# Decoder layer on one core: TensorE's order in and behind the cross-attention rearranged, with idle transposes in its waits

## The diff under test

TensorE's order in an attention step was: scores, values, inverse sums, ranks, turned rows, probabilities turned, output product, router. It becomes: scores, output product, turned rows, values, inverse sums, router, ranks, probabilities turned. The loop has 16 steps where it had 18; what the last two did is written out behind it, and the work of the last pieces is interleaved with the shared expert's products in another order. VectorE, ScalarE and GpSimd follow with orders of their own, and some groups get other banks. For the last three pieces VectorE computes two small terms of the norm that GpSimd computed. SyncE looks up the rows of two blocks ahead of its wait for the sorted rows, where it looked up six. `keep_busy` makes TensorE transpose the identity into a bank that nobody reads then: 3 times ahead of each turned query but the first, 13 times behind the first scores, 22 times ahead of the experts and 40 times behind them. The core of the diff (the list `GROUPS` in the new order with its banks, and ScalarE's own order, are left out):

```diff
@@ -444,10 +456,10 @@
...
             sp.wait_ge(*READ[("tables", 0)])
-            first = [rows_at(b) for b in range(IN_SLOTS)]
+            first = {b: rows_at(b) for b in range(2)}
             sp.wait_ge(sorted_written, 16 * TT * TOP)
             for b in range(IN_SLOTS):
-                load_rows(b, first[b])
+                load_rows(b, first[b] if b < 2 else rows_at(b))
...
@@ -571,9 +583,14 @@
...
+            def keep_busy(where, n):
+                for k in range(n):
+                    tr(where[:, 0:P], ident[:, :], ident[:, :])
             for i in range(PR):
+                acquire(pe, ("qT", i))
+                if i > 0:
+                    keep_busy(ps(("qT", i)), 3)
                 pe.wait_ge(qrot_ready, i + 1)
-                acquire(pe, ("qT", i))
...
@@ -657,39 +674,55 @@
...
+            def scores_of(s):
...
+                complete(ins, ("S", s))
+            def turned_probs(b):
+                for g in range(KC):
+                    u = KC * b + g
+                    acquire(pe, ("T", u))
+                    pe.wait_ge(probs_ready, b + 1)
+                    for k in range(4):
+                        ins = tr(ps(("T", u))[:, k * P:(k + 1) * P],
+                                 probs[b % 2][:, (KC * k + g) * P:(KC * k + g + 1) * P], ident[:, :])
+                    complete(ins, ("T", u))
+            for s in range(B):
+                scores_of(s)
+                if s == 0:
+                    acquire(pe, ("T", 0))
+                    keep_busy(ps(("T", 0)), 13)
+                for i in due("y", s):
+                    projected(i)
+                for i in due("turned", s):
+                    turned(i)
                 if s >= PV_LAG:
                     values(s - PV_LAG)
                 for tile in due("spread", s):
                     spread_inverse(tile)
+                for i in due("scored", s):
+                    scored(i)
                 for i in due("ranked", s):
                     ranked(i)
-                for i in due("turned", s):
-                    turned(i)
-                if 0 <= s - T_LAG < B:
-                    for g in range(KC):
-                        u = KC * (s - T_LAG) + g
-                        acquire(pe, ("T", u))
-                        pe.wait_ge(probs_ready, s - T_LAG + 1)
-                        for k in range(4):
-                            ins = tr(ps(("T", u))[:, k * P:(k + 1) * P],
-                                     probs[(s - T_LAG) % 2][:, (KC * k + g) * P:(KC * k + g + 1) * P], ident[:, :])
-                        complete(ins, ("T", u))
-                for i in due("y", s):
-                    projected(i)
-                for i in due("scored", s):
-                    scored(i)
+                if s >= T_LAG:
+                    turned_probs(s - T_LAG)
+            values(B - 2)
+            turned_probs(B - 1)
+            spread_inverse(6)
+            values(B - 1)
+            ranked(3)
+            turned(4)
+            spread_inverse(7)
+            scored(4)
+            projected(5)
+            projected(6)
...
@@ -720,23 +753,21 @@
...
-            spread_inverse(7)
-            projected(6)
             shared_up(0, ("g",))
+            ranked(4)
+            shared_up(0, ("u",))
             turned(5)
-            ranked(4)
+            shared_up(1, ("g",))
             scored(5)
-            shared_up(0, ("u",))
             turned(6)
+            shared_up(1, ("u",))
+            scored(6)
             ranked(5)
-            scored(6)
-            shared_up(1, ("g",))
+            shared_up(2, ("g",))
             ranked(6)
-            shared_up(1, ("u",))
             tile_counts()
-            shared_up(2), shared_up(3, ("g",))
+            shared_up(2, ("u",)), shared_up(3)
             tables()
-            shared_up(3, ("u",))
             for i in range(PR):
                 shared_down(i)
@@ -795,6 +826,7 @@
...
                 pe.wait_ge(*READ[key])
+            keep_busy(bank[7], 22)
             w = {0: find_weights(0)}
...
@@ -808,6 +840,7 @@
...
 
+            keep_busy(bank[2], 40)
             for t in range(TT):
...
@@ -941,6 +974,11 @@
...
                     dve.wait_ge(bias_added, PR)
                 add_stats(("y", i), PIECES[i], mv_ready)
+                if i >= VE_BY_DVE:
+                    sl = tiles_of_piece(i)
+                    dve.wait_ge(mv_ready, TT + end_of_piece(i))
+                    v.tensor_scalar(ve[:, 0, sl], mv[:, sl, 1], LN_EPS, None, ALU.add)
...
@@ -986,38 +1024,43 @@
...
                 for tile in due("spread", s):
                     divided(tile)
+                for i in due("y", s):
+                    add_y(i)
                 for tile in due("inverse", s):
                     inverse(tile)
                 for i in due("norm", s):
                     norm_h(i)
-                for i in due("y", s):
-                    add_y(i)
                 for i in due("place", s):
-                    place_rows(i), sum_weights(i)
+                    sum_weights(i), place_rows(i)
                 for i in due("scored", s):
                     route(i)
+            divided(6)
+            norm_h(4)
+            inverse(7)
+            sum_weights(3), place_rows(3)
             divided(7)
+            route(4)
+            add_y(5)
+            sum_weights(4), place_rows(4)
             add_y(6)
             norm_h(5)
-            place_rows(4), sum_weights(4)
             norm_h(6)
             route(5)
...
@@ -1044,8 +1087,6 @@
...
-
-            shared_mul(0)
             link(v.tensor_scalar(own_count[:, :], own_count[:, :], float(-HT), 0.0, ALU.add, ALU.max))
             link(v.tensor_tensor(overlap[:, :], tile_id[:, :], own_base[:, :], ALU.subtract))
@@ -1055,7 +1096,7 @@
...
             ins.then_inc(table_ready, 1)
-            shared_mul(1)
+            shared_mul(0), shared_mul(1)
...
@@ -1356,9 +1412,12 @@
...
             def gains(i):
                 sl, n = tiles_of_piece(i), len(PIECES[i])
-                pool.wait_ge(mv_ready, TT + end_of_piece(i))
-                g.tensor_scalar(ve[:, 0, sl], mv[:, sl, 1], LN_EPS, None, ALU.add)
-                link(g.tensor_scalar(ve[:, 1, sl], mv[:, sl, 1], 1 + RMS_EPS, RMS_EPS * LN_EPS, ALU.mult, ALU.add))
+                if i >= VE_BY_DVE:
+                    pool.wait_ge(ve_ready, i - VE_BY_DVE + 1)
+                else:
+                    pool.wait_ge(mv_ready, TT + end_of_piece(i))
+                    g.tensor_scalar(ve[:, 0, sl], mv[:, sl, 1], LN_EPS, None, ALU.add)
+                    link(g.tensor_scalar(ve[:, 1, sl], mv[:, sl, 1], 1 + RMS_EPS, RMS_EPS * LN_EPS, ALU.mult, ALU.add))
                 g.tensor_tensor(scales[:, :, sl], ve[:, :, sl], neghalf[:, 0:2 * n].rearrange("p (k t) -> p k t", k=2), ALU.pow)\
...
@@ -1393,8 +1452,11 @@
...
-            send_rows(2, 3, 4), send_rows(3, 0, 4)
-            factors(5), factors(6)
+            send_rows(2, 3, 4), send_rows(3, 0, 2)
+            factors(5)
+            send_rows(3, 2, 3)
+            factors(6)
+            send_rows(3, 3, 4)
             for i in (4, 5, 6):
                 send_rows(i, 0, 4)
```

More of the change, by code:

```diff
@@ L254, in decoder_layer @@
         late_sum_ready = sem("late_sum_ready")
+        ve_ready = sem("ve_ready")
         sum_ready, sum_read, y_used, final_stats = sem("sum_ready"), sem("sum_read"), sem("y_used"), sem("final_stats")
@@ L298, in decoder_layer @@
         T_LAG, PV_LAG = 1, 2
+        VE_BY_DVE = 4
         STEPS = B + PV_LAG
@@ L309, in decoder_layer @@
         idle_sum = lambda s: 6 + (s - 4) // 2 % 2
-        for s in range(STEPS):
-            if s < B:
-                group(("S", s), "V", 0, RT)
+        for s in range(B):
+            group(("S", s), "V", 0, RT)
+            for i in due("y", s):
+                group(("y", i), "V", 4)
+            for i in due("turned", s):
+                group(("hT", i), "A", idle_sum(s))
             if s > PV_LAG and s % 2 == 1:
@@ L326, in decoder_layer @@
-            for i in due("scored", s):
[L327 to L332, removed]
+        for u in range(KC * (B - 1), KC * B):
+            group(("T", u), "A", 4 + u % 2)
+        group(("inv", 6), "V", 6)
+        group(("O", 7), "A", 0)
+        group(("rank", 3), "A", 5)
+        group(("hT", 4), "A", 3)
+        group(("inv", 7), "V", 2)
+        group(("r", 4), "A", 4)
@@ L333, in decoder_layer @@
+        group(("y", 5), "V", 7)
+        group(("y", 6), "V", 6)
+        group(("g", 0), None, 0)
         group(("rank", 4), "A", 5)
+        group(("u", 0), None, 1)
+        group(("hT", 5), "A", 3)
+        group(("g", 1), None, 2)
         group(("r", 5), "A", 4)
-        group(("u", 0), None, 1)
-        group(("hT", 6), "A", 6)
+        group(("hT", 6), "A", 3)
+        group(("u", 1), None, 7)
+        group(("r", 6), "A", 4)
         group(("rank", 5), "A", 5)
-        group(("r", 6), "A", 4)
@@ L339, in decoder_layer @@
-        group(("g", 1), "A", 2)
+        group(("g", 2), None, 6)
```

(94 more changed lines are left out.)

9 lines of the change are left out of this document (4 added, 5 removed).

## The program it belongs to

```python
# x: (16, 64, 256); 32 heads of 8; 32 experts, 4 for each token
kvt = cumsum((x @ Wk.T) * (x @ Wv.T), over a sequence) * 0.25
x = layernorm(x + (x @ Wq.T * kvt) @ Wo.T)        # linear attention
# cross-attention with a context of 64 rows per sequence
q, k = rope(x @ Wq), rope(ctx @ Wk);  v = ctx @ Wv
w = softmax(q @ k.T / sqrt(8))                     # per head and sequence, 64 x 64
x = layernorm(x + (w @ v) @ Wout + bout)
# experts
h = rmsnorm(x) * norm_w
scores = softmax(h @ router_w.T)                   # 1024 tokens x 32 experts
topk_w, topk_ids = top_k(scores, 4);  topk_w /= topk_w.sum()
xs = h[tokens sorted by expert]
ys = (silu(xs @ w1_gate[e]) * (xs @ w1_up[e])) @ w2[e]
routed = sum over the 4 of ys * topk_w
shared = (silu(h @ sg) * (h @ su)) @ sd
out = layernorm(x + x + routed + shared)
```

## Where the time went without the edit

| what | value |
|---|---|
| time, median of 3 runs | 302.54 us (301.14 to 305.76) |
| the profiled execution: its time, its span | 302.26 us, 300.5 us |
| mean granted TensorE clock | 0.941 |
| busy: TensorE, VectorE, GpSimd, ScalarE | 252.7, 182.5, 130.9, 123.4 us |
| chain that ended last: TensorE, VectorE, issue | 59%, 23%, 6% |
| attention's scores, first to last step | about 65 to 132 us |
| expert blocks | about 178 to 268 us |

### One profiled run, no edit

How to read it: one execution, slowest core, us unless ns; L and a number is a source line. 1 busy time by engine, 2 the same in 40 slices (tenths; PEclk the granted TensorE clock), 3 DMA queues, 4 the chain that set the end, 5 groups by cost and what they waited for, 6 DMA issues and landing times.

```text
span 300.5 us, 7217 instructions
## 1 busy us (share of the span) xinstructions
PE 252.7 (84%) x2702; PEld 175.7 (58%) x2702; DVE 182.5 (61%) x475; ACT 123.4 (41%) x271; POOL 130.9 (44%) x194
## 2 busy tenths in 40 slices
PE   4799998958999898998787979999999999960940
PEld 4655477837788787776543655666666556530520
DVE  1599458656687889994557422544444777750790
ACT  2412259674655665875243222333333333300041
POOL 8900003571000217777567300555555555552690
PEclk9999999995899999999799998999999999995795
DMA  7999996600000002259512143354444443104941
GB/s 220 336 342 348 350 212 113 205 1 2 2 4 2 2 4 73 91 151 308 159 55 89 70 114 100 110 158 132 132 123 134 134 131 108 45 2 135 349 163 53
DMA packets 37410, 39.54 MB, mean 132 GB/s; under 512 B 5076, under 2 KB 35200, under 8 KB 37377
## 3 DMA queue, kind: packets, MB, share of 16 engines
q1 hardware_dynamic: 33536, 30.66, 35.9%
q0 software_dynamic: 3840, 8.43, 8.0%
HBM read 27.49 MB, written 13.68 MB: 137 GB/s over the span
## 4 chain that ended last, share of the span: by engine, by line
PE 59%; DVE 23%; issue 6%; DMA 4%; ACT 2%; SPq 2%; POOL 1%; DVEq 0%; POOLq 0%
PE psum L770 14%; PE psum L788 6%; PE psum L700 4%; PE psum L523 4%; DVE negmax L993 4%; PE psum L752 4%; DVE region_w L997 3%; PE psum L668 3%; PE psum L571 2%; PE psum L597 2%; PE psum L686 2%; PE psum L720 2%; DMA region_q<-in_ctx_dram 2%; PE psum L650 2%; PE psum L780 2%
## 5 line engine op out<-in xcount | busy, mean ns | idle before, releaser
L1406 POOL DMA_INDIRECT routed_rows<-region_w,dest x48 | 47.9, 998 | 56.0 <-DVE region_w L1095 48.6
L770 PE MATMUL psum<-big,region_o 128*64 x192 | 48.2, 396 | 0.4 <-ACT region_o L1271 0.4
L1376 POOL DMA_INDIRECT sorted_rows<-region_v,row_i x32 | 31.7, 989 | 10.1 <-issue 7.2
L770 PEld LDWEIGHTS psum<-big,region_o 128*64 128x64 f32 x192 | 25.0, 140 | 15.6 <-issue 5.6
L1271 ACT ACTIVATE region_o<-psum,nw 128x256 f32<-128x256 f32 x48 | 20.0, 470 | 33.4 <-PE psum L752 33.4
L1083 DVE TENSOR_TENSOR region_w<-psum,region_w 128x256 f32<-128x256 f32 x24 | 10.2, 424 | 38.7 <-ACT region_w L1276 38.7
L772 PE MATMUL psum<-big,region_o 128*64 128x256 f32 x128 | 32.7, 401 | 0.0
L1140 ACT ACTIVATE region_w<-psum 128x512 f32<-128x512 f32 x35 | 19.4, 599 | 17.7 <-PE psum L686 14.8
L788 PE MATMUL psum<-big,region_o 128*64 x96 | 24.9, 382 | 1.3 <-DVE region_o L1086 1.2
L993 DVE TENSOR_REDUCE negmax<-psum 128x16 f32<-128x1024 f32 x16 | 19.5, 1216 | 10.4 <-PE psum L668 10.4
L1172 ACT ACTIVATE res<-res,shift,scales 128x256 f32<-128x256 f32 x24 | 13.7, 593 | 24.6 <-DVE shift L921 24.5
(11 more groups left out here) (206 smaller groups left out, 592.4 us busy)
## 6 DMA issues: line engine op xcount, KB each, us to landing
big<-in_L_ffn_w_dram SPq DMA_DIRECT2D x3, 2560.0 KB, 20.1
region_q<-sorted_rows SPq DMA_DIRECT2D x64, 64.5 KB
big<-routed_rows SPq DMA_DIRECT2D x8, 512.0 KB, 7.7
big<-in_L_ffn_w_dram SPq DMA_DIRECT2D x3, 768.0 KB, 8.1
sorted_rows<-fill SPq DMA_DIRECT2D x1, 2064.0 KB, 26.4
region_q<-sorted_rows SPq DMA_DIRECT2D x16, 129.0 KB
big<-in_L_ffn_w_dram SPq DMA_DIRECT2D x3, 512.0 KB, 5.4
res<-in_x_dram SPq DMA_DIRECT2D x2, 512.0 KB, 4.7
```

The source lines that it names most:

```text
L770: mm(gu[0:HT, n * GU:(n + 1) * GU], xT_b[:, c, n * P:n * P + HT], big[:, c * GU:][:, bass.ds(at[n], GU)], start=(c == 0), stop=(c == KC - ...
L1376: g.indirect_dma_start(sorted_rows[:, :], bass.IndirectOffsetOnAxis(ap=row_i[:, t, k:k + 1], axis=0), send[:, t, k, :], None).then_inc(sor ...
L1406: g.indirect_dma_start(routed_rows[:, :], bass.IndirectOffsetOnAxis(ap=dest[:, slot, n:n + 1], axis=0), y_e[slot][:, n, :], None, bounds_c ...
```

## On the chip

Run time went up by 1.0%.

The changed kernel took 303.00 us (median of 19 runs, 300.11 to 305.76), the kernel before 302.43 us (19 runs, 297.53 to 305.76). The ratio is 1.0105, with a 95% interval of 1.0072 to 1.0137; 2.5% faster was forecast. This ratio, like those of the experiments, leaves out a kernel's runs that took over 1.5% more than its fastest one, which by that rule is 10 of the 19 before and 2 of the 19 after, so it says 1.0% slower where the medians of all runs say 0.2%. Both say that the forecast gain did not come. The profiled execution took 303.85 us with a span of 302.1 us, and the mean granted clock was 0.948 (before 302.26, 300.5 and 0.941).

A forecast was written before the change was run, and what follows sets the result against it. TensorE was taken to set the pace around the change, alternating with VectorE in attention's steps. The sum was 302.5 - 2.0 - 1.5 - 3.5 - 0.5 = 295.0 us, range 290.5 to 300.0.

The forecast's parts named there:

- Idle transposes keep the clock up in attention's first steps: First attention steps: filling TensorE's waits behind the first scores and for rotated queries keeps the clock up; 2.0 us gained.
- The new order in attention's steps: Attention's steps: moving router, output product and turned rows forward fills TensorE's waits of 2.9 and 2.0 us; 1.5 us gained.
- Behind attention the new order recovers 3.5 of 7.8 idle us: From 134 to 178 us: other work fills waits for the shared products' buffers and router's round trips; 3.5 us gained.
- The idle transposes ahead of the experts: Start of the experts: 22 transposes cost about 2.4 us and win back about as much through the clock; counted 0.
- The forty at the end: Final sums: forty transposes of some 4.4 us may or may not hold the clock; 0.5 us counted of about 1.2.
- The way to end slower: At attention and ahead of the experts: idle transposes delay ready work without clock gain; about 306.5 us, slower given 0.03.

## Review

### Why the prediction was wrong

The forecast was 295.0 us, 2.5% faster; the kernel took 303.00 us where it had taken 302.43, and the ratio came out at 1.0105 (interval 1.0072 to 1.0137).

**The main cause.** Between the last scores of attention and the first expert block the kernel lost 8.4 us (48.16 us became 56.53), more than the 4.9 us that attention gained. Two gaps on TensorE, each followed by a stretch of half clock, made most of it:

- A stop of 1.55 us at 135 us with no semaphore to wait for, and the lower clock level from about 137.6 to 144.5 us. Issuing one load of expert weights 12 us later, and changing nothing else, took away the stop, kept the clock at 1.00, and shortened the way from the last scores to the tile counts by 4.3 us (31.03 became 26.68). The kernel took 298.35 us, 0.9853 (0.9809 to 0.9897) of the time before.
- A wait of 5.74 us at 156.4 us for VectorE's first product of gate and up, which the change had moved behind a chain of small table steps; the lower level from about 158 to 168.4 us followed. Filling that wait with 50 idle transposes, without shortening it, cut the stretch from the tile counts to the first down product by 3.1 us; moving the product back to the middle of the chain cut it by 3.0 us, of which 1.5 are the shorter wait. The kernels took 301.01 and 300.37 us, both 1.001 of the time before (0.9966 to 1.0061 and 0.9958 to 1.0065).

The waiting instruction of the second gap, in the timeline of the kernel after:

```profile
162.15 3.78 PE L733 MATMUL psum<-xT,su_s 128*128 128x512 f32 x4 [5.74 <-DVE region_w L1068]
...
168.76 1.88 PE L733 MATMUL psum<-xT,su_s 128*128 128x512 f32 x4
```

Four matmuls of the same shape take 3.78 us in the low stretch and 1.88 behind it.

How long each stretch took, in us, one execution of each kernel; every row but the first is the changed kernel with the one edit named:

| kernel | first to last scores | to the first shared product | to the tile counts | to the first down product | to the first expert block | to the first final sum |
|---|---|---|---|---|---|---|
| before | 65.17 | 17.89 | 11.36 | 10.16 | 8.75 | 99.41 |
| changed, as it is | 60.24 | 17.52 | 13.51 | 15.03 | 10.47 | 97.55 |
| one weight load later | 60.25 | 14.14 | 12.54 | 14.23 | 10.48 | 97.47 |
| no early idle transposes | 62.43 | 14.16 | 12.53 | 14.91 | 10.48 | 97.45 |
| no idle transposes at all | 62.49 | 14.15 | 12.55 | 14.84 | 8.83 | 98.74 |
| long wait filled | 60.22 | 17.13 | 12.54 | 11.96 | 10.47 | 97.37 |
| VectorE's product moved back | 60.24 | 17.22 | 12.54 | 12.01 | 10.47 | 97.70 |

The three kernels without the stop agree on 14.15 us from the last scores to the first shared product, within 0.01, and the kernels with it take 17.1 to 17.5. So the 8.4 us lost divide, as an estimate from these rows, into 4.3 for the stop and the low clock behind it, 3.0 for the move of VectorE's product with its low clock, and 1.7 for the idle transposes ahead of the experts, less 0.7 that the order gains.

Point by point:

- **Idle transposes keep the clock up in attention's first steps: 2.0 us. Right.** From 65 to 75 us the clock was 1.00 where it had been 0.60, eight transposes took 1.06 us where they took 1.94, and the fifth scores started 2.3 us earlier (78.21 against 80.50 us). With the 22 early ones taken out again, attention took 2.2 us more. Missed was what the same transposes do 60 us later: without them there was no stop near 135 us, from the first scores to the tile counts it took 89.1 us against 91.3, and the kernel took 302.16 us, 0.9986 of the time before (0.9954 to 1.0018).
- **The new order in attention's steps: 1.5 us. Right in kind, too low.** From the first to the last scores it took 65.17 us before and 62.43 or 62.49 with the new order without early idle transposes: 2.7 us.
- **Behind attention the new order recovers 3.5 of 7.8 idle us. This is the step that failed.** I read idle time as a stock that a better order draws down, and took the clock of 0.96 there as given. From the last scores to the first down product the time did not fall by 3.5 us: it rose by 6.7, from 39.41 to 46.06 us. The order made one gap of 5.7 us out of smaller waits, and two low stretches came where there had been one short one. In the prediction the move of VectorE's first product behind the table chain did not appear at all, though it stands in the diff. With both gaps cured, the new order would take some 38.7 us there (an estimate: 14.15, 12.54 and 12.01 us of the table), 0.7 us less than before; so the term was also too large without the gaps, as far as these three stretches do not depend on each other. Putting the shared products back among the ranks as well did not help (304.15 us, 1.0116, 1.0008 to 1.0224, few runs): the wait for VectorE fell to 2.0 us and others of 2.5 and 1.2 us rose.
- **The idle transposes ahead of the experts: zero. Right within half a microsecond.** From the first down product to the first block it took 10.47 us, and 8.83 with no idle transposes, so 1.6 us were paid; from the first block to the first final sum 97.55 us against 98.74, so 1.2 came back, with the clock at 1.00 from 178 to 184 us against 0.72 before. The 2.4 us for 22 of them, said to be the pace of eight in 1.09 us, are not that row's pace, which gives 3.0; the forty at the end took 4.58 us, which is 2.5 for 22.
- **The forty at the end: 0.5 us. Nothing.** They ran from 269.99 to 274.57 us, TensorE then idled for 4.5 us, and the clock was 0.50 again when the first sums came. The end took 22.99 us, and 22.98 before.
- **The way to end slower** was named as idle transposes that delay ready work with no clock for it. The slowdown came, but not that way: those in attention and ahead of the experts held the clock where they stood, and the loss arose between them.

**What the stop is.** The records point to TensorE's own instructions, arriving late behind the weight load. Both the load and the early idle transposes are needed: with either taken away there was no stop, in one profiled execution each (in two kernels for the transposes). The same group of products was cut in two in each of the four kernels that have both the 22 early idle transposes and the load in its early place (stops of 1.6, 1.7, 1.8 and 2.3 us), each time behind the 3777th instruction of TensorE that the trace records. The traces also record packets of 16 KB of a kind "instruction" on a DMA queue of their own; in the kernel after 17 of them start between 90 and 273 us, on average one for 256 of TensorE's recorded instructions. The last such packet ahead of the 3778th instruction:

| kernel | packet, from and to | 3778th instruction | us from the packet's end |
|---|---|---|---|
| changed, as it is | 134.28 to 135.17 | 136.72, behind the stop | 1.55 |
| long wait filled | 134.27 to 135.19 | 136.55, behind the stop | 1.36 |
| VectorE's product moved back | 135.02 to 135.92 | 137.44, behind the stop | 1.52 |
| shared products put back | 135.11 to 136.02 | 137.41, behind the stop | 1.39 |
| one weight load later | 132.18 to 133.30 | 135.51, no stop | 2.21 |
| no early idle transposes | 138.69 to 139.57 | 141.57, no stop | 2.00 |
| no idle transposes at all | 137.52 to 138.54 | 140.52, no stop | 1.98 |

So where TensorE stopped, it went on 1.4 to 1.6 us after the packet had landed, and where it did not, the packet had been there for 2.0 to 2.2 us. With the load in its early place the packet came 10.0 us after the one ahead of it (from 124.29 to 134.28), and 7.5 us after it with the load later (from 124.67 to 132.18). Without the early idle transposes the packet came as late behind the load (8.9 us after its issue, 8.4 in the kernel after), but 22 transposes fewer stand ahead, so that the 3778th instruction is a later piece of the work, which was not due yet. The Trainium skill, "Runtime: NRT & Kernel Launch", section "Instruction fetch mechanics", says that the sequencer fetches its instructions by its own DMA queue in blocks of 256, and calls the cost of crossing a block "mostly hidden". The trace here agrees with the queue and the 256, and differs in that 1.55 us were not hidden. That the queue is TensorE's and that the 3778th instruction opens a block is inferred from these counts; no record names either.

**Open.** Curing both gaps at once was not tried. Each stretch above is read from one execution of each kernel, and the executions of one kernel differ by several us with the clock; what sets the clock of an execution is not shown.

### What to carry to other kernels

Where the clock can fall, a wait costs more than its length: what follows it runs slow, so add up the gaps that a new order makes in one place, not the idle share of the stage, and look at each engine's list for a product that moved behind a serial chain. Where an engine stops in the middle of a group with no semaphore to wait for, look for the last instruction packet and for a bulk load ahead of it. A saving early in a kernel must be followed to the next point where transfers saturate; here 22 idle transposes that won 2.2 us moved the place where the next instructions were needed, and one load issued 12 us later took the stop away. Idle transposes paid where they bridged a wait right up to the next work, and did nothing where 4.5 us of idle time were left behind them.

### What the runs showed of the hardware

- TensorE stopped for 1.55 to 2.28 us inside a group of small matmuls, waiting for no semaphore, in each kernel in which 22 more transposes stood ahead and a weight load filled the DMA engines (share 1.07 from 134 to 136 us). Either ingredient taken away removed it. The stop ended 1.4 to 1.6 us after a late packet of instructions had landed.
- The granted clock fell from the upper to the lower level behind that stop and inside the wait of 5.7 us, and the dense work that followed ran at the lower level at first (1.00 to 0.50, from about 137.6 to 144.5 us and from about 158 to 168.4 us). Four matmuls with 512 columns took 3.78 us at the lower level and 1.88 at the upper.
- Fifty idle transposes in a wait of under 6 us kept the clock at 1.00 through it and through the 14 us around it.
